# A four-layer low-rank chain on one core: new order of work on VectorE, ScalarE and GpSimd, two quantiser levels moved, a shorter gate chain

**Profiler page.** How to read it: one execution, slowest core, us unless ns; L and a number is a source line. 1 busy time by engine, 2 the same in 40 slices (tenths; PEclk the granted TensorE clock), 3 DMA queues, 4 the chain that set the end, 5 groups by cost and what they waited for, 6 DMA issues and landing times.

```text
span 110.9 us, 1975 instructions
## 1 busy us (share of the span) xinstructions
PE 103.7 (93%) x644; PEld 97.5 (88%) x644; DVE 78.4 (71%) x234; ACT 58.4 (53%) x139; POOL 34.3 (31%) x41
## 2 busy tenths in 40 slices
PE   4939999999999999998999999999999999999970
PEld 4937569999999899998999999989999999999960
DVE  5796989599999999999867612883736363618720
ACT  7759657599998789769843112104313131314131
POOL 2087959999945808611200000000000000000000
PEclk9995569999999999999999999999999999999999
DMA  2999973499960000024682500203333131200222
GB/s 47 271 379 364 332 204 87 103 317 313 325 174 0 6 0 0 0 52 77 189 235 59 151 0 0 48 3 112 105 82 111 38 112 34 95 0 6 95 95 95
DMA packets 10361, 13.07 MB, mean 118 GB/s; under 512 B 1424, under 2 KB 6928, under 8 KB 10096
## 3 DMA queue, kind: packets, MB, share of 16 engines
q1 hardware_dynamic: 10352, 12.96, 38.8%
HBM read 7.18 MB, written 2.10 MB: 84 GB/s over the span
## 4 chain that ended last, share of the span: by engine, by line
PE 59%; DVE 17%; ACT 12%; issue 5%; DMA 3%; SPq 0%; ACTq 0%; DVEq 0%
PE ps L954 22%; PE ps L1075 13%; PE ps L1083 12%; ACT ps L476 7%; DVE level_sum L718 6%; PE ps L1116 5%; DMA lora_raw<-in_lora 3%; PE ps L1096 3%; PE ps L1102 2%; DVE qc_split L691 2%; DVE ps L712 2%; DVE normalized L730 1%; PE ps L1090 1%; PE ps L1110 1%; ACT qc_split L470 1%
## 5 line engine op out<-in xcount | busy, mean ns | idle before, releaser
L954 PE MATMUL ps<-qc_split,w_split 128*128 128x344 f32 (+2 forms) x144 | 23.3, 322 | 0.4 <-DVE w_split L288 0.3
L954 PEld LDWEIGHTS ps<-qc_split,w_split 128*128 128x128 f32 x144 | 22.6, 188 | 0.8 <-DVE w_split L288 0.8
L1075 PE MATMUL ps<-r_split,xt_split 128*128 128x368 f32 x96 | 17.7, 331 | 0.0
L1083 PE MATMUL ps<-r_split,xt_split 128*128 128x328 f32 x96 | 17.7, 320 | 0.0
L1075 PEld LDWEIGHTS ps<-r_split,xt_split 128*128 128x128 f32 x96 | 16.1, 188 | 0.0
L476 ACT ACTIVATE ps<-level_sum,step 128x512 f32<-128x512 f32 x20 | 13.5, 691 | 2.8 <-DVE level_sum L718 2.8
L1083 PEld LDWEIGHTS ps<-r_split,xt_split 128*128 128x128 f32 x96 | 14.9, 189 | 0.0
L718 DVE SCALAR_TENSOR_TENSOR level_sum<-normalized,thr,ps 128x512 f32<-128x512 f32 x20 | 14.2, 740 | 0.3 <-ACT ps L476 0.2
L954 PE MATMUL ps<-p3c_split,w_split 128*128 128x324 f32 x96 | 14.3, 310 | 0.0
L954 PEld LDWEIGHTS ps<-p3c_split,w_split 128*128 128x128 f32 x96 | 14.2, 188 | 0.0
L622 ACT ACTIVATE v_rows<-ps 128x48 fp32r<-128x48 f32 x8 | 1.7, 211 | 14.6 <-issue 11.2
(11 more groups left out here) (115 smaller groups left out, 182.5 us busy)
## 6 DMA issues: line engine op xcount, KB each, us to landing
x_raw<-in_x SPq DMA_DIRECT2D x2, 1024.0 KB, 7.0
out_dram<-out_rows SPq DMA_DIRECT2D x7, 256.0 KB, 2.1
r_split<-r_split SPq DMA_DIRECT2D x8, 204.0 KB, 2.4
w3c_raw<-in_w3c SPq DMA_DIRECT2D x4, 324.0 KB, 4.1
w_raw<-in_w SPq DMA_DIRECT2D x2, 512.0 KB, 5.9
s_hi<-t_split SPq DMA_DIRECT2D x16, 46.5 KB, 2.1
s_hi<-t_split SPq DMA_DIRECT2D x6, 93.0 KB, 6.4
w<-in_w SPq DMA_DIRECT2D x2, 256.0 KB, 7.0
```

The lines of the kernel that those rows point to most:

```text
L954: mm = pe.matmul(dst, lhs(a), rhs(b), start=(first and n == 0), stop=(last and n == 3 * len(terms) - 1))
L1075: mm = pe.matmul(ps[:, SETS[b % 3][1], 0:CB], xt[:, u, b, k], r_cols(b, k, w), start=(k == 0 and n == 0), stop=False, skip_group_check=True)
L1083: pe.matmul(ps[:, SETS[b % 3][0], 0:CA], xt[:, u, b, k], r[:, w, k, 0:CA], start=(k == 0 and n == 0), stop=False, skip_group_check=True)
```

**Starting point.**

| | before |
|---|---|
| median of 3 runs | 114.33 us (112.78 to 114.67) |
| time of the profiled execution | 113.13 us |
| its span | 110.9 us |
| TensorE busy | 103.7 us, 93% |
| VectorE busy | 78.4 us, 71% |
| ScalarE busy | 58.4 us, 53% |
| GpSimd busy | 34.3 us, 31% |
| mean granted TensorE clock | 0.969 |

**Computes.**

```python
# layer 0: weights quantised against an 8-entry codebook, low-rank delta of rank 64
lora_delta = lora_B @ lora_A * 0.5
cb = codebook / max(|codebook|)
normalized = (weight + lora_delta).reshape(O, 4, 128) / exp(scale_log)
quantized = cb[searchsorted((cb[:-1] + cb[1:]) * 0.5, normalized, side='left')]
w = (quantized - normalized) + normalized
x = x + x @ ((w * scale).reshape(O, I) + lora_delta).T
# layer 1: an adapter of rank 16 for each of the 8 batches
x = x + (x @ B[ids1].T) @ A[ids1].T
# layer 2: dense W plus an adapter of rank 32 chosen for each batch
x = x + x @ W2.T + 0.5 * (x @ loraA[ids2]) @ loraB_w.T
# layer 3: dense W, and the top 2 of 8 experts by logits with a language bias
logits = x @ Wr.T + 5.0 * one_hot(language)
gates = softmax over the top 2, placed in 8 columns
x = x + x @ W3.T + 2.0 * einsum('bter,bte,eor->bto', x @ A3.T, gates, B3)
```

**Modification.** The diff reorders the lists of VectorE, ScalarE and GpSimd and of some matmuls, and in detail:

- 23 warm-up transposes are issued, not 19.
- The identities are added to W3 and W2 on VectorE, not on GpSimd.
- The banks of the ring are given out anew: t2 is in the ring, and the first product qc0 has the two banks beside it.
- The seven thresholds are made in four VectorE instructions, two of which take strided pairs, not in seven.
- The first level of groups 2 and 3 is computed on GpSimd into an SBUF tile (`above_last`), and w0_low(1) is on GpSimd too.
- The last matmuls of t1a and t1b, those that need the last piece of qc, stand behind those that need the pieces before it; the product al waits for one half of the adapter only.
- The gate chain multiplies by the reciprocal of the sum in its last instruction, and has one wait less for each of its parts.
- The rows of v are turned by a float32r matmul against an identity in float32r.

```diff
...
-    WARM_UPS, WARM_AGAIN = 13, 6
+    WARM_UPS = 23
...
 
-        TURNS = [n for n in USES if n[0:2] != "t2"]
-        BANK = {n: i % RING for i, n in enumerate(TURNS)} | {"t2a": RING, "t2b": RING + 1}
+        TURNS = ["t2a", "t2b"] + [n for n in USES if n[0:2] != "t2" and n[0:3] != "qc0"]
...
-
-            def w3_identity(k):
...
-
-            def w2_identity(i):
-                pool.wait_ge(ld_w2[i], 16)
-                d = diagonal(w2, D, 2 * i, 2)
-                pool.tensor_tensor(d, d, eye, ALU.add).then_inc(eye2, 1)
 
...
+
+                pool.wait_ge(cb_made, 13)
+                pool.wait_ge(q_n[g], 1)
+                pool.tensor_scalar(above[:, g % 2], nrm[:, g], thr[:, 6:7], step[:, 6:7], ALU.is_gt, ALU.mult)\
+                    .then_inc(q_sum[g], 1)
 
             def a_low():
...
 
-            w3_identity(0)
-            w3_identity(1)
-            w3_identity(2)
-            w3_identity(3)
-            w2_identity(0)
+            w2_low(pool, 3)
             ld_identity(0)
-            ld_identity(1)
-            w2_identity(1)
-            w2_low(pool, 3)
             normalize(0)
             normalize(1)
+            ld_identity(1)
+            a_low()
+            normalize(2)
             ld_identity(2)
             ld_identity(3)
-            a_low()
-            normalize(2)
-            b_low()
             normalize(3)
             l2_low(0)
             base(0)
+            l2_low(1)
+            above_last(2)
+            above_last(3)
+            scale_back(pool, 0)
             base(1)
-            l2_low(1)
+            lang_copy()
+            scale_back(pool, 1)
+            b_low()
+            iota_copy()
+            w0_low(pool, 1)
+            lang_distance()
             base(2)
             base(3)
-            scale_back(pool, 0)
-            scale_back(pool, 1)
-            lang_bias()
-
-            pool.wait_ge(w0_lo[1], 1)
-            for b in range(X_POOL):
-                x_low(pool, b)
             scale_back(pool, 2)
             scale_back(pool, 3)
+            lang_bias()
+            x_low(pool, 0)
+            x_low(pool, 1)
+            x_low(pool, 2)
 
...
-                src = bia[:, g % 2] if s == 0 else acc[:, g % 2].rearrange("p k n -> p (k n)")
+                src = (bia[:, g % 2] if s == 0 and g < 2
+                       else (above if s == 0 else acc)[:, g % 2].rearrange("p k n -> p (k n)"))
+                if s == 0 and g >= 2:
+                    act.wait_ge(q_err[g - 2], 1)
                 act.activation(bia[:, g % 2], src, ACT.Identity, bias=step[:, 5 - s:6 - s]).then_inc(q_bias[g], 1)
...
                 act.activation(r2_s[:, HI], r2, ACT.Copy).then_inc(r2_hi, 1)
+
+            def turn_identity():
+                act.activation(ident_r[:], ident[:], ACT.Copy).then_inc(turner, 1)
...
@@ -529,89 +538,90 @@
             act.activation(s_lo[:].rearrange("p i (a n) -> p (i a) n", n=SW // 6),
                            ident[:, None, 0:SW // 6].to_broadcast([P, 6 * NS, SW // 6]), ACT.Copy, scale=0.0)\
                 .then_inc(s_zeroed, 1)
-            r2_high()
-            scale_exp()
             lora_a_high()
             lora_b_high()
+            r2_high()
             p3_high(0)
             hi_of("ld0")
             p3_high(1)
-            hi_of("ld1")
             p3_high(2)
             p3_high(3)
+            hi_of("ld1")
+            hi_of("ld2")
+            scale_exp()
             w2_high(0)
             w2_high(1)
-            hi_of("ld2")
+            hi_of("ld3")
             w2_high(2)
+            hi_of("t2a")
             w2_high(3)
-            hi_of("ld3")
-            hi_of("t2a")
             hi_of("t2b")
-            a_high()
-            b_high()
             hi_of("qc0a")
             hi_of("qc0b")
+            a_high()
+            hi_of("qc1a")
+            b_high()
+            add_step(0, 0)
             l2_high(0)
-            add_step(0, 0)
-            hi_of("qc1a")
             add_step(1, 0)
             add_step(0, 1)
             hi_of("qc1b")
+            hi_of("qc2a")
+            add_step(0, 2)
             add_step(1, 1)
-            add_step(0, 2)
-            hi_of("qc2a")
             l2_high(1)
-            add_step(1, 2)
             add_step(0, 3)
             hi_of("qc2b")
-            add_step(1, 3)
+            add_step(1, 2)
+            turn_identity()
             add_step(0, 4)
             hi_of("qc3a")
-            add_step(1, 4)
+            add_step(1, 3)
             add_step(0, 5)
             hi_of("qc3b")
-            add_step(1, 5)
+            add_step(1, 4)
             hi_of("al")
             x_high(0)
-            x_high(1)
-            x_high(2)
             add_step(2, 0)
+            add_step(1, 5)
+            add_step(2, 1)
             hi_of("alt")
             w0_high(0)
-            add_step(2, 1)
             add_step(3, 0)
+            hi_of("t1a")
             add_step(2, 2)
+            add_step(3, 1)
+            add_step(2, 3)
             w0_high(1)
-            add_step(2, 3)
-            hi_of("t1a")
-            add_step(3, 1)
-            hi_of("t1b")
             add_step(2, 4)
             add_step(3, 2)
+            hi_of("t1b")
+            add_step(2, 5)
+            x_high(1)
...
@@ -693,6 +708,18 @@
                         ins = dve.scalar_tensor_tensor(lo, src, by, hi.bitcast(F32), ALU.mult, ALU.subtract)
                 ins.then_inc(low, 1)
 
+            def w3_identity(k):
+                if k == 0:
...
+                dve.tensor_tensor(d, d, ident[:, None, :], ALU.add).then_inc(eye3, 1)
+
+            def w2_identity(i):
...
                 if s == 0:
-                    dve.wait_ge(cb_made, 16)
+                    dve.wait_ge(cb_made, 13)
                     dve.wait_ge(q_n[g], 1)
-                    if g >= 2:
-                        dve.wait_ge(q_err[g - 2], 1)
-                    else:
-                        dve.wait_ge(low, LOWS["t2b"])
...
+
+            inner = thr[:, 1:6:4]
+
+            def thr_after():
+                dve.wait_ge(cb_made, 9)
+                dve.tensor_tensor(thr[:, 2:7:4], thr[:, 2:7:4], inner, ALU.max).then_inc(cb_made, 1)
+
+            def thr_before():
+                dve.wait_ge(cb_made, 9)
+                dve.tensor_tensor(thr[:, 0:5:4], thr[:, 0:5:4], inner, ALU.min).then_inc(cb_made, 1)
+
+            def thr_left():
+                dve.wait_ge(cb_made, 11)
+                dve.tensor_scalar(thr[:, 0:3], thr[:, 0:3], thr[:, 3:4], None, ALU.min).then_inc(cb_made, 1)
...
+            cb_largest()
+            cb_smallest()
+            cb_magnitude()
+            cb_guarded()
+            cb_inverse()
+            cb_divided()
+            cb_sums()
+            cb_steps()
             lora_a_low()
             lora_b_low()
-            dve.wait_ge(cb_made, 6)
-            dve.tensor_tensor(mid[:], cbn[:, 0:7], cbn[:, 1:8], ALU.add).then_inc(cb_made, 1)
-            dve.tensor_tensor(step[:, 0:7], cbn[:, 1:8], cbn[:, 0:7], ALU.subtract).then_inc(cb_made, 1)
+            w3_identity(0)
+            cb_halves()
+            w3_identity(1)
+            thr_after()
+            thr_before()
+            thr_left()
+            r2_low()
+            w3_identity(2)
             p3_low(0)
-            dve.wait_ge(cb_made, 7)
-            dve.tensor_scalar(mid[:], mid[:], 0.5, None, ALU.mult).then_inc(cb_made, 1)
+            w3_identity(3)
             p3_low(1)
             p3_low(2)
+            w2_identity(0)
             p3_low(3)
-            dve.wait_ge(cb_made, 9)
-
-            m1, m3, m5 = mid[:, 1:2], mid[:, 3:4], mid[:, 5:6]
-            dve.tensor_scalar(thr[:, 6:7], mid[:, 6:7], m5, m3, ALU.max, ALU.max).then_inc(cb_made, 1)
-            dve.tensor_scalar(thr[:, 5:6], m5, m3, None, ALU.max).then_inc(cb_made, 1)
-            dve.tensor_scalar(thr[:, 4:5], mid[:, 4:5], m5, m3, ALU.min, ALU.max).then_inc(cb_made, 1)
-            dve.tensor_scalar(thr[:, 3:4], m3, 1.0, None, ALU.mult).then_inc(cb_made, 1)
-            dve.tensor_scalar(thr[:, 2:3], mid[:, 2:3], m1, m3, ALU.max, ALU.min).then_inc(cb_made, 1)
-            dve.tensor_scalar(thr[:, 1:2], m1, m3, None, ALU.min).then_inc(cb_made, 1)
-            dve.tensor_scalar(thr[:, 0:1], mid[:, 0:1], m1, m3, ALU.min, ALU.min).then_inc(cb_made, 1)
+            scale_inverse()
+            w2_identity(1)
             w2_low(dve, 0)
             w2_low(dve, 1)
+            w2_low(dve, 2)
+            thr_right()
             shift(0)
-            w2_low(dve, 2)
             shift(1)
-            shift(2)
-            shift(3)
-            dve.wait_ge(t_zeroed, 4)
             lo_of("t2a")
             lo_of("t2b")
             lo_of("qc0a")
+            lo_of("qc0b")
...
             level(1, 0)
             level(0, 1)
-            lo_of("qc1a")
             level(1, 1)
             level(0, 2)
+            lo_of("qc1a")
             lo_of("qc1b")
+            level(0, 3)
             level(1, 2)
-            level(0, 3)
```

(189 more changed lines are left out.)

31 lines of the change are left out of this document (12 added, 19 removed).

**Forecast.** TensorE, busy almost the whole span, was taken as the bound, so only its slow or empty time could be won: 2.0 us at the start, 0.4 and 0.3 us, 2.7 us in all, from 114.33 to 111.6 us (range 109.6 to 114.4).

**Outcome.** The edit saved 4.9% of the run time.

| | before | after |
|---|---|---|
| median | 113.67 us (112.78 to 114.67, 4 runs) | 107.82 us (107.73 to 107.96, 4 runs) |
| profiled execution, time and span | 113.13 and 110.9 us | 107.96 and 106.2 us |
| TensorE busy | 103.7 us, 93% | 101.2 us, 95% |
| VectorE busy | 78.4 us, 71% | 74.1 us, 70% |
| GpSimd busy | 34.3 us, 31% | 34.6 us, 33% |

The ratio is 0.951, with a 95% interval of 0.942 to 0.960.

The account below looks back on a forecast made before the run.

Parts of the forecast that it names:

- The start: From the warm-up transposes to the first qc product: the clock stays up and that product is done about 2 us sooner.
- TensorE's wait for the splits of p3 and W2: Second wait at the beginning, expected to bind once the clock stays up, leaving a gain of about 2 us.
- the gap: TensorE's 1.71 us idle between warm-up transposes and lora_B's low half, expected to halve with 23 transposes ending near 6.5 us.
- The quantiser: VectorE loses two levels and w0_low(1), about 2.2 us, so that the 2.0 us won earlier is carried through.
- the lead: TensorE's time won before the quantiser, to be kept there by taking about 2.2 us of work off VectorE.
- GpSimd's price: Cost of one 128x512 compare and multiply on GpSimd in the quantiser, taken as 1.3 us.
- the rival: 512 elements take GpSimd about 5.5 us, delaying the first scale_back by 7 us: 117 us; slower by over 2%: 0.12.
- The tail: TensorE's 0.6 us wait for the last gated product: two fewer chain links win 0.4 us, float32r transposes maybe 0.3 us.

**Why the prediction was right in direction and too small in size.**

**Main cause.** The kernel got 5.85 us faster mainly because TensorE keeps its high clock at the start and the new order of the lists keeps it fed there. TensorE now works almost without a pause from its first real product on (it waits 0.3 us in all), and its clock stays at the high level. Before, it idled for 1.71 us ahead of that product and then ran at half clock from 8.7 to 15.5 us; now it idles for 0.14 us, the granted clock is 1.0 throughout, and the 12 matmuls of that product take 3.16 us instead of 4.35 us. With 19 warm-up transposes instead of 23 in the changed kernel, and nothing else undone, the clock fell to 0.5 again from 8.6 to 15.4 us, the x stage began 3.11 us later, and the median was 110.25 us, not 107.82. That fewer warm-ups bring the clock down is shown; how much idle time it takes is not. In other variants 0.54 us of it was followed by a fall, and 0.73 and 0.95 us were not.

**The order is the other half.** The old order with 26 transposes, which has 0.17 us of idle time and the clock up at the start, took 112.09 us. There TensorE waited 1.0 us for the low halves of W2, and the x stage began at 60.99 us, 2.87 us later than in the changed kernel (0.40 us of it from a later lora load). The profiled spans show that neither half is enough: 110.9 us before, 109.9 us with the old order and the clock up, 109.3 us with the new order and the clock down at the start, 106.2 us with both. The pieces of the order other than the identities and the moved levels were not undone one by one.

**The start: the step that failed.** The prediction expected the clock to stay up, and it did. But it then held that TensorE's wait for the splits of p3 and W2 would bind, and so allowed 2.0 us for the start. This is the step that failed: in the changed kernel TensorE waited for none of these splits and was busy from 6.83 us on. By the profiles the start gave 3.47 us: 0.51 us to the first product and 2.96 us from there to the first qc matmul. The 2.96 us are pace, as TensorE was busy all that time in both kernels: 4.35 us became 3.16 us for the first 12 matmuls, and 5.49 us became 3.73 us for the next 24 (timelines before and after):

```profile
11.62 5.49 PE L954 MATMUL ps<-p3c_split,r_split 128*32 128x328 f32 x24
```

```profile
9.91 3.73 PE L1027 MATMUL ps<-p3c_split,r_split 128*32 128x328 f32 x24
```

The prediction's own reading, half clock from 8.7 to 15.5 us with TensorE at work, pointed to as much as 3.4 us, half of those 6.8 us, as an estimate. The wait that it feared was met in the old order alone, where TensorE waited 1.0 us for the low halves of W2 with 26 transposes.

Of the 0.51 us, 0.25 us is a lora load that landed at 4.80 us instead of 5.05 us, which the change did not touch. The other half was missed. The lora low half was held up by GpSimd: it took 0.94 us while GpSimd added an identity beside it, takes 0.68 us now, and took 0.94 us again with the identities back on GpSimd.

```profile
6.34 0.94 DVE L745 TENSOR_TENSOR lora_b_split<-lora_raw,lora_b_split 64x512 fp32r<-64x512 f32 x1
```

```profile
6.09 0.68 DVE L769 TENSOR_TENSOR lora_b_split<-lora_raw,lora_b_split 64x512 fp32r<-64x512 f32 x1
```

(The first is the timeline of the kernel before, the second that of the kernel after.) An identity of W3 costs 0.28 us on VectorE; on GpSimd the four took 0.83 us each by the mean. With the identities on GpSimd again the first product began 0.58 us later (0.32 of that from a later load), the idle time was 0.73 us, and the median was 109.82 us. The prediction let the gap halve, to 0.85 us, and it came out at 0.14 us.

**A part outside the span, which the prediction had no term for.** With the identities on VectorE, the time outside the recorded span is shorter too. Every recorded execution takes 2.12 to 2.26 us longer than its span where GpSimd adds the identities of W3 and W2 (the old order, whatever its warm-ups, and the new order with the identities moved back), and 1.73 to 1.84 us where VectorE does. That is 0.4 us of the gain, and no profile shows what fills it.

**The baseline was not one number.** The kernel before has executions from 112.65 to 114.83 us, and the prediction took 2.7 us from 114.33 by an account of a profiled execution of 113.13 us. Of the 14 for which the clock is on record, the seven with a mean of 1.0 are the slow ones, 114.12 to 114.83 us, and the seven with 0.968 or 0.969 took 112.65 to 114.07 us. The old kernel with 23 transposes shows what that can mean: at 114.73 us the column read 1.0, but twelve 512-column matmuls took 457 ns each, against 263 ns in the changed kernel, and it went on so until about 18 us. The Trainium skill, page "TensorE: Matmul & The Clock Gate", section "Wait — 56ns, not 53.3ns?", has matmuls of 512 columns start 426.7 ns apart when cold and 215.7 ns when warm; the first is near this 457 ns. The same page of the Trainium skill says in its section "Seeing it yourself" that the clock's trace events have been seen to be unreliable on trn2. No profile of an execution of the unaltered old kernel at 114.3 us exists here, so that it ran at the low level there is inferred. The changed kernel's four runs lie within 0.23 us.

**Where the missing 3.15 us are.** The gain by medians is 5.85 us, not 2.7. Of the 3.15 us between them, 1.47 us is the start, 0.44 us the stages of qc to r, which had no term, 0.09 us the tail, 0.47 us the time outside the span, and 0.68 us that the profiled executions are not the medians, 0.54 us of it before.

**The quantiser: right that the lead could be kept, wrong in what it was worth.** The prediction counted the levels and the low half moved off VectorE as what keeps the start's gain, with no term of their own. The r blocks went from 23.61 to 23.01 us as the wait between them went. With the moved work on VectorE again, the other changes kept, TensorE waited 1.03 us ahead of t1's last product (0.28 us in the changed kernel) and 0.69 us ahead of the first r block, the clock fell to 0.5 from 35.6 to 42.4 us, and the kernel took 112.86 us by the median and 111.11 us in the one execution with a mean clock of 1.0. So this move carries 3.3 to 5.0 us once the start is fast. In the profiled execution of it the span was 4.1 us longer: the r blocks began 1.77 us later and took 2.44 us longer. The parts of the change do not add up: undone one at a time, the four extra warm-ups, the identities, the moved work and the gate chain cost 2.4, 2.0, 5.0 and 1.1 us by the medians, more than the 5.85 us of the whole.

**GpSimd's price: 2.08 us, not 1.3.** One 128x512 compare and multiply took 2.08 us. The estimate was too low, but the rival, 5.5 us for 512 elements a partition from 0.82 us for 64, was further off (and eight times 0.82 us is 6.6 us, not 5.5). The two compares took 4.15 us and were done at 30.67 us; VectorE had finished what `scale_back(0)` reads at 30.56 us. The slip cost about 0.1 us there, and after its transposes had begun TensorE waited for nothing of GpSimd's.

**The tail: right in sum, wrong in its parts.** The prediction said 0.4 us for the gate chain and 0.3 us for the float32r turn of v; the stage got 0.79 us shorter. With the old gate chain and the new turn the stage took 48.88 us, as before, so the chain gave all that can be seen, and the 0.3 us put down for the turn did not come. Before, the last batch's gates were these seven links, one after another (timeline of the kernel before, VectorE: start, us):

```profile
104.27 0.14 DVE L897 TENSOR_SCALAR gate_weights<-gate_weights 128x1 f32<-128x1 f32 x1
...
104.45 0.16 DVE L898 RECIPROCAL gate_weights<-gate_weights 128x1 f32<-128x1 f32 x1
104.65 0.16 DVE L899 TENSOR_TENSOR gate_weights<-gate_weights 128x1 f32<-128x1 f32 x1
104.85 0.29 DVE L900 TENSOR_SCALAR gate<-iota,top_f,gate_weights 128x8 f32<-128x8 f32 x1
105.17 0.29 DVE L901 TENSOR_SCALAR gate<-iota,top_f,gate_weights 128x8 f32<-128x8 f32 x1
...
105.50 0.17 DVE L902 TENSOR_TENSOR gate<-gate 128x8 f32<-128x8 f32 x1
105.70 0.29 DVE L905 TENSOR_TENSOR h_gated<-ps,gate 128x128 f32<-128x128 f32 x1
```

They last from 104.27 to 105.99 us, 1.72 us. After, there are five, and two of them run beside another:

```profile
100.15 0.28 DVE L969 TENSOR_SCALAR gate<-iota,top_f,gate_weights 128x8 f32<-128x8 f32 x1
...
100.34 0.15 DVE L970 TENSOR_SCALAR gate_weights<-gate_weights 128x1 f32<-128x1 f32 x1
100.47 0.23 DVE L972 SCALAR_TENSOR_TENSOR gate<-iota,top_f,gate 128x8 f32<-128x8 f32 x1
100.62 0.15 DVE L974 RECIPROCAL gate_weights<-gate_weights 128x1 f32<-128x1 f32 x1
100.81 0.35 DVE L977 SCALAR_TENSOR_TENSOR h_gated<-ps,gate_weights,gate 128x128 f32<-128x128 f32 x1
```

They last from 100.15 to 101.16 us, 1.01 us: 0.71 us less, and TensorE's wait of 0.6 us is gone. In the middle batches, where TensorE has other work, nothing changed: one batch takes 5.46 us from part to part before (83.67 to 89.13 us in the chain that ended last) and 5.49 us after (74.11 to 79.60), or 5.46 us (79.60 to 85.06).

**What to carry to other kernels.**

Fill TensorE's time up to its first real product completely, and look at the granted clock just behind it and at the mean duration of one form of matmul there, as the clock alone can mislead: here four transposes of 0.22 us each decided over 2.4 us. Then ask whether the other engines can feed it at the high clock, because a new wait further on costs its own length and may be followed by a fall of the clock. Where a forecast rests on stretches at half clock with the engine at work, price them by the durations of the same forms at either level. When a kernel's runs fall in groups, find what differs between them before taking the median as the base of a forecast.

**What the hardware did that was not expected.**

- A wait of 1.03 us in the middle of the kernel, up to 34.6 us, was followed by a granted clock of 0.5 from 35.6 to 42.4 us. The length of the idle time alone does not tell whether the clock falls. In the profiled executions, idle time ahead of the first product of 1.71, 1.42 and 0.54 us was followed by a fall to 0.5 (at 8.7, 8.6 and 10.0 us); after 0.95, 0.73, 0.17 and 0.14 us the first 12 matmuls ran at the high level (3.02 to 3.16 us); after 0.79 us they ran at the low one from their first on (5.49 us). What decides in between is open.
- An execution took 0.4 us less outside its recorded span when VectorE, not GpSimd, added the identities of W3 and W2 (1.73 to 1.84 us in 16 executions, 2.12 to 2.26 us in all others). The cause is open.
- Two small GpSimd operations stretched beside a VectorE operation with both inputs in SBUF. The conversion of 8 elements of the ids took 0.18 us before and 0.70 us after, where it overlapped a VectorE addition from 32.85 to 33.54 us:

```profile
32.89 0.70 POOL L373 CAST lang<-ids 128x8 f32<-128x8 int32 x1
```

  The Trainium skill, page "SBUF — State Buffer", section "Who interferes with whom", says that a VectorE instruction with two inputs in SBUF contends with a GpSimd instruction that reads SBUF. This row agrees, and so do the other conversion of 8 elements (0.18 us before, 0.71 us after, beside a VectorE addition at 37.07 us) and the VectorE subtraction of 0.94 us beside GpSimd above.
